# Subtract-and-scale of two layer norms: from two VectorE passes to one ScalarE activation per row tile

## The diff under test

The multiply-and-subtract becomes `rstd * x + shift`, with `shift = -mean * rstd`. VectorE makes `shift` alone (128x2), and ScalarE applies it with one Identity activation for each tile. In a step with a batch b, VectorE makes `shift1` ahead of its first rounding pass, and ScalarE's two activations of the first norm stand ahead of the GELUs. Those of the second norm stand ahead of ScalarE's read of the transposed rows. `xn2` shares the buffer of `attn`.

```diff
@@ -165,7 +166,8 @@
         stats2 = sb("stats2", [P, NT, 6])
         mv2 = sb("mv2", [P, NT, 2])
         rstd2 = sb("rstd2", [P, NT])
-        xn2 = sb("xn2", [P, NT, D])
+        shift2 = sb("shift2", [P, NT])
+        xn2 = attn
         nT2 = hi("nT2_hi", nT2_lo_part)
 
         hT = cw_place.rearrange("p k c -> p (k c)")[:, 0:NM * L].rearrange("p (m q) -> p m q", m=NM), hT_lo_part
@@ -213,6 +215,8 @@
         mask_out = sem("mask_out")
         x_in = sem("x_in")
         ln1 = sem("ln1")
+        shift1_done, shift2_done = sem("shift1_done"), sem("shift2_done")
+        xt_done, xn2_done = sem("xt_done"), sem("xn2_done")
         rstd1_done, rstd2_done = sem("rstd1_done"), sem("rstd2_done")
         xres_in = sem("xres_in")
         xres_done = sem("xres_done")
@@ -413,7 +417,7 @@
 
             def step(h, a, b):
                 def row_norm():
-                    pool.wait_ge(ln1, 5 * h + 3)
+                    pool.wait_ge(ln1, 3 * (h + 1))
                     nc.gpsimd.tensor_tensor(rstd1[:], rstd1[:], minus_half[:], ALU.pow).then_inc(rstd1_done, 1)
 
                 if h is not None:
@@ -433,7 +437,7 @@
                 if h is not None and a is None:
                     setup()
                 if b is not None:
-                    pool.wait_ge(ln2, 5 * (b + 1))
+                    pool.wait_ge(xn2_done, NT * (b + 1))
                     nc.gpsimd.tensor_tensor(x1[:], x1[:], row[:, R_B2:R_B2 + 1, :].to_broadcast([P, NT, D]),
                                             ALU.add).then_inc(x1b2_done, 1)
                 if a is not None:
@@ -479,7 +483,7 @@
                 graph_difference(2)
                 graph_difference(3)
                 if a is not None:
-                    pool.wait_ge(ln2, 5 * a + 3)
+                    pool.wait_ge(ln2, 3 * (a + 1))
                     nc.gpsimd.tensor_tensor(rstd2[:], rstd2[:], minus_half[:], ALU.pow).then_inc(rstd2_done, 1)
                 if h is not None and a is not None:
                     pool.wait_ge(mid_done, 2 * h + 2)
@@ -512,8 +516,17 @@
                     nc.scalar.activation(adj_f.rearrange("p t m l -> p (t m l)"),
                                          adj_i[:].rearrange("p t m l -> p (t m l)"), ACT.Copy).then_inc(adjf_done, 1)
 
+                def rows_normalised():
+
+                    act.wait_ge(shift1_done, h + 1)
+                    for t in range(NT):
+                        nc.scalar.activation(xt[:, t], xt[:, t], ACT.Identity, bias=shift1[:, t:t + 1],
+                                             scale=rstd1[:, t:t + 1]).then_inc(xt_done, 1)
+
                 if b is not None:
                     table(0, ACT.Gelu)
+                    if h is not None:
+                        rows_normalised()
                     act.wait_ge(mlp_psum, b)
                     for m in range(NM):
                         act.wait_ge(h_psum, NM // 2 * b + m // 2 + 1)
@@ -523,6 +536,8 @@
                             edges_in()
                 if a is not None or b is not None:
                     table(1, ACT.Exp)
+                if a is not None and b is None:
+                    rows_normalised()
 
                 def normed_in():
 
@@ -655,6 +671,11 @@
                     graph_weights(3)
                 if a is not None:
 
+                    act.wait_ge(shift2_done, a + 1)
+                    act.wait_ge(x2T_psum, a)
+                    for t in range(NT):
+                        nc.scalar.activation(xn2[:, t], x1[:, t], ACT.Identity, bias=shift2[:, t:t + 1],
+                                             scale=rstd2[:, t:t + 1]).then_inc(xn2_done, 1)
                     act.wait_ge(x2T_psum, a + 1)
                     act.wait_ge(h_psum, NM // 2 * a)
                     if b is None:
@@ -676,19 +697,18 @@
                 for t in range(NT):
                     last = nc.vector.bn_stats(stats[:, t], src[:, t])
                 last.then_inc(sem_, 1)
-                dve.wait_ge(sem_, 5 * n + 1)
+                dve.wait_ge(sem_, 3 * n + 1)
                 nc.vector.memset(pause[:], 0.0)
                 for t in range(NT):
                     last = nc.vector.bn_aggr(mv[:, t], stats[:, t])
                 last.then_inc(sem_, 1)
-                dve.wait_ge(sem_, 5 * n + 2)
+                dve.wait_ge(sem_, 3 * n + 2)
                 nc.vector.tensor_scalar(rstd[:], mv[:, :, 1], EPS, None, ALU.add).then_inc(sem_, 1)
 
-            def normalise(n, src, mv, rstd, dst, sem_, pow_done):
+            def row_shift(n, mv, rstd, shift, sem_, pow_done):
+
                 dve.wait_ge(pow_done, n + 1)
-                for t in range(NT):
-                    nc.vector.tensor_scalar(dst[:, t], src[:, t], mv[:, t, 0:1], rstd[:, t:t + 1],
-                                            ALU.subtract, ALU.mult).then_inc(sem_, 1)
+                nc.vector.scalar_tensor_tensor(shift[:], mv[:, :, 0], -1.0, rstd[:], ALU.mult, ALU.mult).then_inc(sem_, 1)
 
             def rows_out(n):
 
@@ -725,7 +745,7 @@
                                             t[0].rearrange("p k q -> p (k q)"), ALU.subtract).then_inc(sem_, 1)
 
                 if h is not None and a is None:
-                    normalise(h, xt, mv1, rstd1, xt, ln1, rstd1_done)
+                    row_shift(h, mv1, rstd1, shift1, shift1_done, rstd1_done)
                     conditions(0)
                     for n, w in enumerate((wq, wk, wv)):
                         weight_parts(n + 1, qkvw_f32[:, :, n * D:(n + 1) * D], w)
@@ -793,17 +813,16 @@
                                                    cnt[:].rearrange("p t m -> p (t m)"),
                                                    ALU.add, ALU.add).then_inc(addb_step, 1)
 
-                def rows_normalised():
+                def rows_shifted():
                     if h is not None and a is not None:
-                        normalise(h, xt, mv1, rstd1, xt, ln1, rstd1_done)
-
-                if b is not None:
-
+                        row_shift(h, mv1, rstd1, shift1, shift1_done, rstd1_done)
+
+                if b is not None:
+
+                    rows_shifted()
                     for j in range(NM // 2):
                         dve.wait_ge(gelu_done, NM * b + 2 * j + 2)
                         nc.vector.tensor_copy(hT[0][:, 2 * j:2 * j + 2], hT_f32[:, 2 * j:2 * j + 2]).then_inc(hT_hi, 1)
-                        if j == 0:
-                            rows_normalised()
                         if j == HT_LOW_DVE:
                             dve.wait_ge(hT_hi, NM // 2 * b + j + 1)
                             nc.vector.tensor_tensor(hT[1][:, 2 * j:2 * j + 2], hT_f32[:, 2 * j:2 * j + 2],
@@ -965,8 +984,7 @@
                     norm_steps(a, x1, stats2, mv2, rstd2, ln2)
                 middle(1, krest, kp, low_k)
                 if a is not None:
-                    dve.wait_ge(x2T_psum, a)
-                    normalise(a, x1, mv2, rstd2, xn2, ln2, rstd2_done)
+                    row_shift(a, mv2, rstd2, shift2, shift2_done, rstd2_done)
                 if h is not None:
                     dve.wait_ge(v_psum, h + 1)
                     if a is None:
@@ -1138,7 +1156,7 @@
                     if j in SCORES_AT:
                         scores(SCORES_AT.index(j))
                     if j == 2 and h is not None:
-                        pe.wait_ge(ln1, 5 * (h + 1))
+                        pe.wait_ge(xt_done, NT * (h + 1))
                         transpose_tokens(bk[5], xt).then_inc(xnT_psum, 1)
                         if a is None:
                             pe.wait_ge(w_hi, 1)
@@ -1355,7 +1373,7 @@
                     graph_transpose(3)
                     graph_values(1)
                 if a is not None:
-                    pe.wait_ge(ln2, 5 * (a + 1))
+                    pe.wait_ge(xn2_done, NT * (a + 1))
                     transpose_tokens(bk[2], xn2).then_inc(x2T_psum, 1)
                     if b is None:
                         keep_warm(16, bk[5])
```

More of the change, by code:

```diff
@@ L146, in build @@
         rstd1 = sb("rstd1", [P, NT])
+        shift1 = sb("shift1", [P, NT])
         nT = hi("nT_hi", nT_lo_part)
```

## The program it belongs to

```python
normed = layernorm(x) * (1 + scale1) + shift1      # scale, shift from cond
q, k, v = normed @ wq.T + bq, ...                  # 16 heads of 16
x = x + softmax(q @ k.T / 4) @ v @ wo.T + bo
normed = layernorm(x) * (1 + scale2) + shift2
x = x + gelu(normed @ w1.T + b1) @ w2.T + b2
# then graph attention over 20 of the 256 nodes, two directions, and out = x + relu(...)

def layernorm(x):                                  # eps 1e-5
    return (x - mean(x)) * rsqrt(var(x) + eps)
```

## The kernel as it stood

| what | before |
|---|---|
| median of 3 runs | 457.47 us |
| profiled execution | 456.29 us |
| its span | 454.5 us |
| PE busy | 408.1 us (90%) |
| DVE busy | 372.3 us (82%) |
| ACT busy | 240.1 us (53%) |
| POOL busy | 181.0 us (40%) |

### Profiler output for the unedited kernel

The page is one execution under the profiler, slowest core; times in us unless marked ns, Lnnn a source line. Parts: engine busy times, 40 slices in busy tenths (PEclk is TensorE's granted clock), DMA queues, the critical chain, the costliest instruction groups (busy, mean ns, idle before and its releaser), DMA issues.

```text
span 454.5 us, 10579 instructions
## 1 busy us (share of the span) xinstructions
PE 408.1 (90%) x3684; PEld 348.8 (77%) x3684; DVE 372.3 (82%) x793; ACT 240.1 (53%) x474; POOL 181.0 (40%) x193
## 2 busy tenths in 40 slices
PE   3818999999999999999999999999999998989995
PEld 3716689868877788869886888778886987669884
DVE  4737767898998889988998899898988899968464
ACT  2404817375646556474736565656637563647223
POOL 8401123343650547053532456054624352234524
PEclk9958999999999999999999999999999999999998
DMA  7793360017500480029201660039000820010000
GB/s 259 282 134 147 100 120 21 2 49 137 80 1 25 119 99 23 1 54 163 43 1 47 122 68 23 1 116 121 23 1 24 156 58 2 25 53 23 2 1 23
DMA packets 26617, 31.26 MB, mean 69 GB/s; under 512 B 3024, under 2 KB 25056, under 8 KB 26336
## 3 DMA queue, kind: packets, MB, share of 16 engines
q1 hardware_dynamic: 26592, 30.93, 32.1%
HBM read 16.10 MB, written 2.11 MB: 40 GB/s over the span
## 4 chain that ended last, share of the span: by engine, by line
PE 37%; issue 22%; DVE 18%; POOL 12%; DMA 5%; ACT 3%; SPq 2%; POOLq 1%; DVEq 1%
PE bk L1132 8%; PE bk L1017 6%; PE bk L1067 5%; POOL s L473 4%; PE bk L1094 3%; PE bk L1026 3%; PE bk L1166 3%; PE bk L1008 3%; DMA mask_scratch<-mrow 2%; DVE qp L762 2%; DVE mx L742 2%; POOL x L466 2%; DMA KS<-kp 2%; DVE cw L804 2%; SPq L339 1%
## 5 line engine op out<-in xcount | busy, mean ns | idle before, releaser
L742 DVE TENSOR_REDUCE mx<-bk 128x2 f32<-128x512 f32 x128 | 82.5, 681 | 14.7 <-PE bk L1067 14.3
L611 ACT ACTIVATE PT<-bk 128x512 f32<-128x512 f32 x128 | 71.8, 595 | 29.3 <-PE bk L1094 29.0
L1067 PE MATMUL bk<-KS,QS 97*128 97x256 bf16 x256 | 49.5, 281 | 8.8 <-DVE mx L742 5.0
L448 POOL TENSOR_TENSOR adj_i<-adj_i,edge 128x880 f32<-128x880 f32 x8 | 15.3, 1918 | 98.0 <-DVE cnt L779 98.0
L1094 PE MATMUL bk<-QS,KS 99*128 99x256 bf16 x256 | 47.2, 275 | 1.1 <-DMA QS<-mxp 0.6
L473 POOL TENSOR_TENSOR s<-s,mx 128x320 f32<-128x320 f32 x32 | 23.3, 728 | 48.1 <-DVE mx L904 48.1
L428 POOL TENSOR_TENSOR hT_lo_part<-hT_lo_part_f,cw 128x512 fp32r<-128x512 f32 x24 | 31.9, 1331 | 17.4 <-DVE cw L804 17.2
L520 ACT ACTIVATE hT_lo_part_f<-bk,col 128x256 f32<-128x256 f32 x64 | 26.9, 473 | 17.9 <-PE bk L1017 17.2
L1166 PE MATMUL bk<-PT,VS 128*32 128x256 f32 x512 | 32.6, 384 | 0.2 <-ACT PT L611 0.2
L1042 PE MATMUL bk<-qkvw_hi 128*128 128x256 f32 x136 | 25.0, 320 | 7.6 <-DMA QS<-qp 7.6
L1240 PE MATMUL bk<-VB,hT_lo_part_f 128*128 128x68 f32 x256 | 31.3, 271 | 0.0
(11 more groups left out here) (157 smaller groups left out, 1116.5 us busy)
## 6 DMA issues: line engine op xcount, KB each, us to landing
QS<-qp SPq DMA_DIRECT2D x48, 128.0 KB, 4.3
KS<-kp SPq DMA_DIRECT2D x48, 128.0 KB, 4.5
adj_i<-in_adj SPq DMA_DIRECT2D x8, 440.0 KB, 3.2
xt<-in_x SPq DMA_DIRECT2D x8, 256.0 KB, 3.1
x<-in_x SPq DMA_DIRECT2D x8, 256.0 KB, 2.7
out<-acc SPq DMA_DIRECT2D x8, 256.0 KB, 2.2
ow_lo_f<-in_ow_w SPq DMA_DIRECT2D x1, 1280.0 KB, 10.5
gw<-in_gat_w SPq DMA_DIRECT2D x1, 1280.0 KB, 13.1
```

What stands on the lines that cost most here:

```text
L611: nc.scalar.activation(PT[:, n % PT_HEADS].rearrange("p t q -> p (t q)"), ST_BK[n % 2][:], ACT.Exp, scale=SCALE).then_inc(exp_done, 1)
L742: nc.vector.tensor_reduce(mx[:, t, n:n + 2], S_BK[j % 2][:].rearrange("p (h q) -> p h q", h=2), AX_X, ALU.max).then_inc(max_done, 1)
L1067: last = mm(S_BK[j % 2][:, i * L:(i + 1) * L], QS[0:SCORE_K, n + i, t * P:(t + 1) * P], KS[0:SCORE_K, n + i, :], start=True, stop=True)
```

## On the chip

Change in run time: +5.7%.

The kernel became slower: 484.18 us, median of 4 runs (480.6 to 485.65), against 457.41 us (median of 4); the ratio is 1.0573, with a 95% interval of 1.0543 to 1.0603. The forecast was 470 us with a range of 462 to 476 us: the sign was right, the time lies outside the range.

The account below looks back on a forecast made before the run. The prediction took a chain through all engines, not one engine, as the bound. Six full steps at 2.4 us lose 14.4 us, the first batch returns some 2: about 12 us slower, 470 us, range 462 to 476.

Parts of the forecast that it names:

- the sign: Whole kernel: slower, with chance 0.87 of slower by over 0.2%, 0.04 within 0.2%, 0.09 faster by over 0.2%.
- Late GELUs, 2.4 us a step: Head of each full step: GELUs end 3.1 us later, first maximum 1.9 to 2.8 late; with second norm 2.4 us.
- Half a microsecond at the second norm: Second norm: ScalarE's passes, behind its own work, end at 265.93 us against 265.45 on VectorE, 0.5 us late.
- Two microseconds back in the first batch: First batch: some 2 us gained, as one VectorE pass took 3.68 us where 0.41 is usual.
- the sum of 12 us: Whole kernel: 14.4 us lost over six full steps, some 2 us back in the first batch, about 12 us slower.
- The way to the other side: Step heads: VectorE, rid of up to 1.8 us, absorbs late GELUs; first batch gains 3 us; 452 us. Faster: chance 0.09.

## Review

### Why the forecast had the sign and the delay right, and the size wrong

**The main cause.** ScalarE runs its queue in order. At the head of each full step the change put two activations that need the first norm's row scale (`rstd`, made by GpSimd) ahead of the eight GELUs, though that scale is ready only about 2 us after the GELUs could start. With these two activations put behind the GELUs, and everything else of the change kept, the kernel took 457.09 us against 456.97 before: the entire loss hangs on this order. It has two parts. With matmuls that nothing reads put into TensorE's waits for rounded GELU outputs, so that the granted clock stayed at 1.00, the changed kernel took 471.74 us: 14.8 us over before, for the late GELUs and a slower start. The other 12.4 us, up to 484.18, went with the clock: behind its waits TensorE ran the second MLP product and the matmuls between at half clock. The profiled executions of the two kernels are 9.7 us apart, and 9.1 us of that stand in five of the full steps.

**Late GELUs, 2.4 us a step: the mechanism right, the size near by some luck.** The forecast was that GELUs would end 3.1 us later, the first row maximum of the attention scores 1.9 to 2.8 us later, and that with the second norm a full step would lose 2.4 us. With both runs laid on each other at the second norm's row scale, the GELUs began 3.1 us late but ended only 2.4 us late, as they no longer waited for TensorE between them. The maximum (277.25 us before, where the forecast read 277.33; 294.30 after) came 2.1 us late. With the clock kept up, a steady step lost 2.1 us. The 2.4 us had in it 0.5 us that was not there, on top of the low end of that range.

**Half a microsecond at the second norm: not there in the steady steps.** The forecast took 0.5 us for ScalarE's later start on that norm. The transposes did come 0.7 us later against the row scale (265.51 and 281.09 us), but the first MLP product did not (268.57 and 283.43, 14.86 us apart where the row scales are 14.91 apart): VectorE's rounding of its input took 0.75 us instead of 1.21. A GpSimd pass that had run beside nearly all of it (to 268.27 us) now overlapped its first 0.16 us only; that this is the reason was not tried. With the second norm alone on ScalarE the kernel took 457.23 us, 1.001 of before.

**Two microseconds back in the first batch: wrong.** The odd VectorE pass of 3.68 us was gone, but TensorE did not wait for it: its condition products, started when their weights landed at 7.25 us, held it, and its transposes of these rows began at 10.69 us before and 10.85 after. Instead some 2 us were lost ahead of the first full step: with the clock kept up, its GELUs came 3.3 us late, of which 1.9 us had gathered before the row scale of that step, 0.7 of them from the second norm on. In the three kernels with both norms on ScalarE, TensorE's transposes of the second batch's rows came 0.6 to 2.3 us later than before; why, and what of this is chance, was not tried.

**The missed term.** The step that failed is the sum of 12 us that made the 470: it priced only the delay, and took TensorE's work behind the delay at its old speed. TensorE's busy time in the 4 us from the GELUs' start fell from 3.95 us to between 1.93 and 2.19 at five of the six heads (3.36 at the first), and at four of them the granted clock then was 0.50 for several us. These steps lost 3.65 to 4.73 us where the delay alone costs 2.1. The loss was 26.8 us.

**The way to the other side** was that VectorE, rid of its passes, would make up for the GELUs. Behind the held GELUs no time came back: VectorE's waits for them ahead of its rounding passes grew from 1.9 to 15.3 us, and the rounding passes themselves from 16.1 to 28.9 us. Why they ran longer was not tried; in the step read, the two long ones ran beside GpSimd passes. With the GELUs put first again, and the passes still on ScalarE, the steady steps did get 0.4 us shorter each, with the first maximum 0.3 us earlier against the second norm's row scale; a slower start, 3.4 us by the time that the second MLP product of the first batch was done, cancelled it.

**A wait without the passes** cost less than its start suggests. With ScalarE only made to wait for the row scale, and no pass moved, the kernel took 463.46 us. GELUs began 2.2 us late, but ran without gaps behind a TensorE that had gone ahead, and a step lost 1.2 us at full clock. VectorE's rounding passes stayed at a mean of 0.52 us, where the change made it 0.90. The clock fell only with wait and passes together.

### What to carry to other kernels

When work moves to an idle engine, ask where in its queue it lands and when its operands are ready: an early place with a late operand holds everything behind it, and here that place alone was worth 27 us, while the moved passes behind the GELUs left the total as it was: 0.4 us gained in each steady step, 3.4 us lost at the start. Where a delay opens waits on TensorE, price it twice: for the time, and for the matmuls behind it at half clock if the granted clock falls behind them. Work taken from a busy engine paid here only once that engine no longer waited for another: VectorE's 12.5 us bought nothing while it waited for GELUs.

### What the runs showed of the hardware that was not expected

The lower clock came without one long pause: the longest single wait at the head shown was 1.13 us, with matmuls between the waits. And nearly the same waits did not always bring it: at the heads that began at 129.25 and 343.21 us TensorE was busy 2.13 and 1.95 of the first 4 us, with waits of 0.50, 1.12 and 0.85 us at the one and 0.68, 1.12 and 0.85 us at the other, and only the second fell to 0.50. Where ScalarE was only made to wait, a longer single wait of TensorE, 1.44 us, left the clock at 1.00.

The bias pass of 128x2 on VectorE took 0.16 us at the first norm and 1.11 us at the second, where GpSimd's next pass ran from 278.74 to 279.89 us beside it; VectorE's pass ended within 0.02 us of it. Making a pass small did not make it short there.

```profile
278.80 1.11 DVE L711 SCALAR_TENSOR_TENSOR shift<-mv,rstd 128x2 f32<-128x2 f32 x1 [0.59 <-POOL rstd L487]
...
287.58 0.16 DVE L711 SCALAR_TENSOR_TENSOR shift<-mv,rstd 128x2 f32<-128x2 f32 x1 [0.26 <-POOL rstd L421]
```

```profile
278.74 1.15 POOL L491 TENSOR_TENSOR kp<-krest,kp 128x512 bf16<-128x512 f32 x1
```
